# Causal mask of the transposed scores: from a TensorE product to a GpSimd integer multiply

## What was changed

In units 2 and 3 the `b` steps no longer add the mask. Behind each exponential GpSimd multiplies the last 256 key-query columns of each head in `probs`, read as 32-bit integers, by an integer tile `keep` of zeros and ones, in place. That is one instruction a `b` step: 8 of 128x512 (unit 2) and 16 of 128x256 (unit 3). The `av` steps of these units wait for that multiply in place of the exponential. On GpSimd the multiplies stand in the same ORDER as its roots and row operations. The mask tile is loaded in two transfers, and only half of it is cast to bf16.

```diff
+MASKED_B = {s: i + 1 for i, s in enumerate(s for s in ORDER if kind(s) == "b" and LAYER[s[1]] == 1)}
...
-        causal = sb("causal", [P, 4 * P], BF16)
+        causal = sb("causal", [P, 2 * P], BF16)
+        keep = sb("keep", [P, 2 * P], I32)
...
-                sp.dma_start(masks[:, :], ins["masks"]).then_inc(mask_in, 16)
+                sp.dma_start(masks[:, 0:2 * P], ins["masks"]).then_inc(mask_in, 16)
+                sp.dma_start(keep[:, :], ins["keep"]).then_inc(keep_in, 16)
...
-                pool.tensor_copy(causal[:, :], masks[:, :]).then_inc(masks_ready, 1)
+                pool.tensor_copy(causal[:, :], masks[:, 0:2 * P]).then_inc(masks_ready, 1)
...
+                def hide_later(step):
+
+                    _, u, g, n = step
+                    if LAYER[u] != 1:
+                        return
+                    if step == FIRST_MASKED:
+                        pool.wait_ge(keep_in, 16)
+                    at, wide = b_at(u, n)
+                    slot = by_probs.index((u, g)) % PROB_SLOTS
+                    p = probs[slot][:, at:at + wide].rearrange("p (h n) -> p h n", n=head_cols(u))[:, :, head_cols(u) - 2 * P:].bitcast(I32)
+                    limit = keep[:, :].rearrange("p (o n) -> p o n", o=1).to_broadcast([P, wide // head_cols(u), 2 * P])
+                    wait(pool, "p_ready", step)
+                    pool.tensor_tensor(p, p, limit, ALU.mult).then_inc(done["p_masked"], 1)
...
-                do = {"k stack": keep_tails, "y": root, "norm": next_rows, "logits": exp_of_logits, "top two": exp_of_gap,
+                do = {"k stack": keep_tails, "b": hide_later, "y": root, "norm": next_rows, "logits": exp_of_logits, "top two": exp_of_gap,
...
-                                masked = LAYER[u] == 1 and c >= KEY_TILES[u] - 2
                                 last = pe.matmul(to, key_rows(u)[:, g, j, c * P:(c + 1) * P], q_stack[u][:, g, :],
-                                                 start=i == 0 and c == 0, stop=not masked, skip_group_check=True)
-                            if LAYER[u] == 1:
-                                last = pe.matmul(dst[:, (i + 1) * wide - 2 * P:(i + 1) * wide], ident16[:, :], causal[:, 2 * P:],
-                                                 start=False, stop=True, skip_group_check=True)
+                                                 start=i == 0 and c == 0, stop=True, skip_group_check=True)
...
-                    wait(pe, "p_ready", ("b", u, g, len(b_items(u)) - 1))
+                    if LAYER[u] == 1:
+                        pe.wait_ge(done["p_masked"], max(MASKED_B["b", u, g, n] for n in range(len(b_items(u)))))
+                    else:
+                        wait(pe, "p_ready", ("b", u, g, len(b_items(u)) - 1))
```

More of the change, by code:

```diff
@@ L176 @@
 FIRST_A, LAST_A = ({s[1:3]: s for s in order if kind(s) == "a"} for order in (ORDER[::-1], ORDER))
+FIRST_MASKED = next(s for s in ORDER if kind(s) == "b" and LAYER[s[1]] == 1)
+MASKED_B = {s: i + 1 for i, s in enumerate(s for s in ORDER if kind(s) == "b" and LAYER[s[1]] == 1)}
 FIRST_SELF = next(s for s in ORDER if kind(s) == "a" and LAYER[s[1]] == 1)
@@ L294, in build @@
         bank = [ctx.enter_context(nc.psum_tensor(f"bank{i}", [P, S], F32)) for i in range(8)]
-        first_in, second_in, third_in, x_late, late_w, patterns_in, ident_in, mask_in, vec_in, key_mask_in, xres_in, expert_in, gate_in = (
-            sem(n) for n in ("first_in", "second_in", "third_in", "x_late", "late_w", "patterns_in", "ident_in", "mask_in", "vec_in",
+        first_in, second_in, third_in, x_late, late_w, patterns_in, ident_in, mask_in, keep_in, vec_in, key_mask_in, xres_in, expert_in, gate_in = (
+            sem(n) for n in ("first_in", "second_in", "third_in", "x_late", "late_w", "patterns_in", "ident_in", "mask_in", "keep_in", "vec_in",
                              "key_mask_in", "xres_in", "expert_in", "gate_in"))
@@ L308, in build @@
         names = ("proj_ready hi_done lo_done q_stack_ready q_stacked k_stack_ready k_kept_low k_kept_high v_ready v_kept a_ready a_taken "
-                 "max_ready max_added b_ready p_ready av_done o_kept turned recip_step normed back_ready "
+                 "max_ready max_added b_ready p_ready p_masked av_done o_kept turned recip_step normed back_ready "
                  "turned_kept y_ready y_added var_ready rstd_ready z_ready xt_ready xt_kept x_step x_new "
@@ L1157, in causal_masks @@
     later = [np.where(keys[None, :] > own[:, None], np.float32(LOW), np.float32(0)) for keys in (own, other)]
-    return np.ascontiguousarray(np.concatenate(later + [m.T for m in later], axis=1))
+    return np.ascontiguousarray(np.concatenate(later, axis=1)), np.ascontiguousarray(np.concatenate(
+        [np.where(m.T < 0, np.int32(0), np.int32(1)) for m in later], axis=1))
 def kernel(**inputs):
@@ L1193 @@
         third = np.concatenate([tails, wv, wo], axis=1)
+        later, keep = causal_masks(parity)
         maps.append({**shared, "x": np.ascontiguousarray(x), "x_rest": np.ascontiguousarray(x.T[:, 2 * P:]),
                      "first": np.ascontiguousarray(first), "second": np.ascontiguousarray(second), "third": np.ascontiguousarray(third),
-                     "key_mask": np.ascontiguousarray(a["mask_BxS2_ik0"][b]).reshape(1, CTX), "masks": causal_masks(parity)})
+                     "key_mask": np.ascontiguousarray(a["mask_BxS2_ik0"][b]).reshape(1, CTX), "masks": later, "keep": keep})
     nc = _bacc.Bacc("TRN2", target_bir_lowering=False, num_devices=CORES)
```

## The program it belongs to

```python
scores = jnp.einsum('bqhd,bkhd->bhqk', Q, Kp) / jnp.sqrt(jnp.float32(HD))
if causal:
    mask = jnp.tril(jnp.ones((Sq, Sk), bool))
    scores = jnp.where(mask, scores, -jnp.inf)
a = jax.nn.softmax(scores, axis=-1)
o = jnp.einsum('bhqk,bkhd->bqhd', a, V)
```

## Where the time went without the edit

| | |
|---|---|
| time, median of 3 runs | 150.53 us (150.3 to 151.06) |
| profiled execution, slowest core's span | 150.3 us (cores 147.7 to 150.3) |
| TensorE products busy | 137.1 us, 91% |
| VectorE busy | 88.1 us, 59% |
| ScalarE busy | 86.2 us, 57% |
| GpSimd busy | 35.1 us, 23% |
| mask products of the transposed scores (L1005) | 32, 9.1 us busy |
| exponentials (L503) | 64, 32.6 us busy |

### One profiled run, no edit

How to read it: one execution, slowest core, us unless ns; L and a number is a source line. 1 busy time by engine, 2 the same in 40 slices (tenths; PEclk the granted TensorE clock), 3 DMA queues, 4 the chain that set the end, 5 groups by cost and what they waited for, 6 DMA issues and landing times.

```text
span 150.3 us, 3439 instructions; the slowest of 8 cores (147.7 to 150.3 us)
## 1 busy us (share of the span) xinstructions
PE 137.1 (91%) x1260; PEld 109.0 (73%) x1260; DVE 88.1 (59%) x276; ACT 86.2 (57%) x213; POOL 35.1 (23%) x56
## 2 busy tenths in 40 slices
PE   6977998999999999999999999978899999889980
PEld 2536986667475687866889988645798798789980
DVE  2844798758459896769994461335435623626353
ACT  3663575847578446826557745525793867266440
POOL 8936992000400204000012000033005000361001
PEclk9995599999999999999999999999999999999999
DMA  5289799950000000000000000000000000000000
GB/s 85 64 147 329 162 276 296 291 166 10 0 0 4 0 0 2 4 0 0 0 7 0 0 4 0 4 0 0 0 7 0 4 0 0 0 21 1 0 2 17
DMA packets 4658, 7.16 MB, mean 48 GB/s; under 512 B 665, under 2 KB 2210, under 8 KB 4642
## 3 DMA queue, kind: packets, MB, share of 16 engines
q1 hardware_dynamic: 4496, 6.91, 17.3%
q10 hardware_dynamic: 146, 0.03, 0.1%
HBM read 6.81 MB, written 0.13 MB: 46 GB/s over the span
## 4 chain that ended last, share of the span: by engine, by line
PE 58%; DVE 13%; issue 11%; ACT 7%; DMA 5%; POOL 3%; SPq 1%; POOLq 0%; DVEq 0%
PE bank L1002 11%; PE bank L961 9%; PE bank L1022 8%; PE bank L1081 6%; PE bank L911 5%; PE bank L1099 3%; DMA second<-in_second 3%; DMA ident<-in_ident 2%; PE bank L897 2%; PE bank L1005 2%; DVE neg_max L718 2%; PE bank L968 2%; POOL rstd L600 2%; ACT v_self L539 2%; DVE k_ctx L698 1%
## 5 line engine op out<-in xcount | busy, mean ns | idle before, releaser
L503 ACT ACTIVATE probs<-bank 128x512 f32<-128x512 f32 (+2 forms) x64 | 32.6, 530 | 24.5 <-PE bank L1005 13.2
L718 DVE TENSOR_REDUCE neg_max<-bank 128x2 fp32r<-128x308 f32 (+3 forms) x64 | 36.4, 595 | 14.8 <-PE bank L961 11.9
L600 POOL TENSOR_TENSOR rstd<-var_eps,minus_half 128x1 f32<-128x1 f32 (+1 forms) x6 | 3.6, 607 | 69.0 <-DVE var_eps L766 69.0
L1081 PE MATMUL bank<-x_t,w 128*128 128x128 f32 x128 | 16.8, 280 | 0.6 <-ACT x_t L525 0.5
L1081 PEld LDWEIGHTS bank<-x_t,w 128*128 128x128 f32 x128 | 15.3, 192 | 1.5 <-ACT x_t L525 0.7
L961 PE MATMUL bank<-k_ctx,q_stack 128*128 128x462 f32 (+2 forms) x48 | 14.6, 374 | 0.6 <-DVE neg_max L718 0.5
L1002 PE MATMUL bank<-q_stack,k_self 128*128 128x128 f32 x96 | 15.1, 285 | 0.0
L1002 PEld LDWEIGHTS bank<-q_stack,k_self 128*128 128x128 f32 x96 | 13.3, 194 | 0.4
L1022 PE MATMUL bank<-probs,v_ctx 128*32 128x256 f32 (+1 forms) x256 | 13.3, 331 | 0.0
L1002 PE MATMUL bank<-q_stack,k_ctx 128*128 128x256 f32 (+1 forms) x64 | 12.2, 300 | 0.5 <-DVE q_stack L725 0.4
L539 ACT ACTIVATE hidden_own<-bank,cols 128x128 f32<-128x128 f32 x32 | 8.9, 372 | 5.0 <-PE bank L1081 5.0
(11 more groups left out here) (148 smaller groups left out, 243.1 us busy)
## 6 DMA issues: line engine op xcount, KB each, us to landing
w<-in_e_w SPq DMA_DIRECT2D x1, 2048.0 KB, 16.6
rows<-in_rows SPq DMA_DIRECT2D x1, 704.0 KB, 11.3
w<-in_w SPq DMA_DIRECT2D x1, 512.0 KB, 6.0
masks<-in_masks SPq DMA_DIRECT2D x1, 256.0 KB, 6.2
x<-in_x SPq DMA_DIRECT2D x1, 256.0 KB, 7.1
second<-in_second SPq DMA_DIRECT2D x1, 192.0 KB, 4.3
third<-in_third SPq DMA_DIRECT2D x1, 192.0 KB, 2.5
first<-in_first SPq DMA_DIRECT2D x1, 144.0 KB, 2.4
```

The costliest lines, as they stand in the source:

```text
L503: act.activation(probs[slot % PROB_SLOTS][:, at:at + wide], bank[B_BANKS[nth_b[step[1:]] % 2]][:, 0:wide], ACT.Exp, scale=SCALE).then_inc( ...
L718: dve.tensor_reduce(to, src, AX.X, ALU.max, negate=True).then_inc(done["a_taken"], 1)
L1081: last = pe.matmul(dst[:, c * P:(c + 1) * P], w1[:, e, c * P:(c + 1) * P], x_t[NL][:, P * t:P * (t + 1)], start=True, stop=True)
```

## On the chip

New time over old: 1.031, so slower.

The changed kernel takes 155.21 us (154.85 to 155.59 us) beside 150.8 us of the kernel before: a ratio of 1.031, 95% interval 1.026 to 1.035, or 4.4 us more by the medians. The forecast was 152.7 us, 2.2 us more. Some executions of a kernel are slow ones, some per cent longer with a lower granted clock on some cores; the ratios and intervals compare the others alone. The profiled execution took 155.08 us, with a span of 153.3 us on its slowest core (the cores 151.9 to 153.3 us).

The account below looks back on a forecast made before the run. From about 55 to 92 us the chain of waits runs along almost always busy TensorE; GpSimd's multiplies delay products with V. Sum: 150.5 - 2.6 + 2.8 + 0.7 + 1.3 = 152.7 us, range 150.7 to 155.6 us (8 in 10).

Parts of the forecast that it names:

- What the mask products cost: TensorE, about 55 to 92 us: at most 24 mask products of 0.125 us come back, 3.0 us, counted as 2.6 us saved.
- The first place: Behind the root ending at 57.24 us: exponentials queue on GpSimd, product with V at 65.8 not 62.80 us, 2.8 us lost.
- the 0.2 us that the forecast took off for slack: At the product with V behind the root ending at 57.24 us: 0.2 us of its delay was slack, leaving 2.8 us lost.
- The second place: Unit 2's last product with V waits some 1.1 us more; 0.7 us is lost, as VectorE holds the chain there.
- The third place: Root ending at 78.17 us stands ahead of two masks: 79.6 us in place of 78.31 us, 1.3 us lost.

## Looking back

### Why the direction was right and the size was not

**The main cause.** Four multiplies of GpSimd that stand right behind the square root of unit 1's residual cost 3.4 of the 4.6 us that were lost: with these four masks alone put back on TensorE, the stretch from that root to the root of unit 3's residual fell from 45.5 to 42.1 us (40.9 us in the kernel before), and the time from 3.1% to 1.1% over that of the kernel before. They act in two ways at once. They keep GpSimd busy, so that the two multiplies that the first causal product with V needs end late; and they hold up VectorE's normalising operations, which read SBUF beside them. Another 1.3 us is the wait behind the root of unit 2's residual. TensorE's mask products were worth only 0.86 us, not the 2.6 us that the forecast counted as saved, and that is the largest error of its sum.

**What the mask products cost (the step that failed most).** The prediction took the 0.12 to 0.13 us that each product holds in the chain of waits as what its removal gives back, 24 times, cut to 2.6 us. With the products removed and nothing put in their place, so that the transposed scores had no causal mask, the work from the root of unit 1 to that of unit 3 was 0.86 us shorter. In unit 3 it happens twice in a row that two score products of `a` steps (L961 before, L979 after) are followed by two `b` steps. The chain of the kernel before, cut behind the first time, and then that of the changed kernel for both:

```profile
83.98 0.29 PE bank L961 x2
84.27 0.53 PE bank L1002 x4
84.80 0.12 PE bank L1005
84.93 0.40 PE bank L1002 x4
85.33 0.12 PE bank L1005
```

```profile
87.01 0.47 PE bank L979 x2
87.48 1.05 PE bank L1019 x8
88.53 0.34 PE bank L979 x2
88.86 1.02 PE bank L1019 x8
89.88 0.22 PE bank L997 x2
```

Before, from 83.98 us to the next step at 86.93 us, this takes 2.95 us with four mask products (L1005); after, from 87.01 to 89.88 us, it takes 2.87 us with none. Four products of 0.12 us gave back 0.08 us. Eight transposed score products (L1019) take 1.05 us, 0.13 us each, where the four behind a mask product had taken 0.40 us, 0.10 us each. The products of the `a` steps between them became slower too, 0.81 us for four in place of 0.57 us. Each transposed score product needs its own 128x128 float weights; eight such loads in a row took 1.01 us. The reading is that a mask product with its 256 columns gave the next load time to run beside it, so that without it the same time shows as slower score products. That the loads set the pace is read from these durations; no run changed the weights alone. Elsewhere a product was worth more: 0.19 us came back in the 6.3 us behind the root of unit 1, and 0.28 us in the 0.7 us behind that of unit 2.

**The first place, the queue behind the root.** The prediction had GpSimd, in program order, finish the sixth multiply at 65.8 us on the clock of the trace before, 9.3 us behind the root, where the product with V had started 6.3 us behind it: 2.8 us lost. With the queue alone at work (either the normalising operations taken off SBUF or the clock held up) the product started 9.11 us behind the root, 2.8 us later than before. The integer multiply took 1.27 us for 512 and 0.73 us for 256 elements, what the float rows gave. This step was right, with one size met by chance: the queue ended 0.2 us sooner than forecast, and the 0.2 us that the forecast took off for slack was not there at the start of this product (the next product with V came 3.08 us behind it in place of 3.36 us, so some slack showed only there).

**What was missed there.** In the changed kernel the product started 10.0 us behind the root, 0.9 us later still, on two cores 10.9 us. The prediction priced the multiplies only as a queue and put their effect on VectorE, and the clock behind a wait, at nothing. The chain for it: the two normalising operations of VectorE took 2.50 us together in place of 0.60 us, beside multiplies of 1.26 us each. When their source was moved to PSUM they took 0.73 us together beside the same multiplies. By the Trainium skill, "SBUF — State Buffer", section "Who interferes with whom", VectorE and GpSimd share one pair of ports under a lock, which a VectorE copy or tensor-scalar from SBUF in its two-port mode must hold for its whole length; whoever starts first keeps the other out. The trace agrees in so far as each of the two operations ended 0.08 us behind the end of a multiply; that they ran in the two-port mode no run here shows. Nor does the trace show GpSimd kept out in its turn: the four multiplies took 4.94 us beside the slow operations and 4.98 us beside those that read PSUM. TensorE was idle for 2.7 us by that, its granted clock then went from 1.00 to 0.50 (1.2 GHz) and was back at 1.00 only by 64 us of the trace, where the idle time had ended at 58.1 us. From the transposes behind that idle time to the end of the last exponential the work took 5.3 us, where it had taken 4.1 us before, 1.2 us longer though its mask products were gone. With dummy products in the idle time, and the slow operations kept, the clock stayed at 1.00 there, the same work took 3.75 us, and the 0.9 us was back. So port and clock are worth 1.9 + 1.2 us on their own path, and 0.9 us above the queue; taking only one away leaves the other or the queue.

**The second place.** The prediction gave 0.7 us to the wait of unit 2's last product with V. The stretch up to it, from unit 2's first product with V, grew by just 0.7 us (the wait itself was 0.9 us), but the stretch behind it, up to the root of unit 2's residual, shrank by 0.8 us. That shorter stretch, 7.67 us, stands in every run with that multiply, and 8.38 to 8.44 us in those without it. VectorE's key copies and row maxima ran through the wait, and set the next root; the wait was not a loss, and the prediction, which had named VectorE as holding the chain there, should have priced it at nothing.

**The third place.** The prediction had two multiplies behind the root of unit 2's residual, 1.3 us lost: measured 1.3 us (0.70 to 2.01 us from the root to the product with V), also with only unit 3's masks on GpSimd.

**The sum.** Forecast 2.8 + 0.7 + 1.3 - 2.6 = 2.2 us. Measured against the kernel before, stretch by stretch, 3.7 - 0.1 + 1.3 - 0.3 = 4.6 us. Against the kernel without any mask the waits show by themselves: 3.9 us in the first place, nothing in the second and 1.6 us in the third, 5.5 us in all where the forecast had 4.8 us; less the 0.86 us of the products this gives the 4.6 us. So of the 2.4 us between forecast and measurement, 1.7 us is the saving that was too large, and 0.7 us the waits: the 0.9 us of port and clock is in them, less the 0.7 us of the second place. The saving had a second fault. A product removed ahead of a wait that GpSimd ends gives nothing back, as the wait then grows by as much; beside the kernel before only the 0.3 us of the last stretch is seen as time saved.

### What to carry to other kernels

The share of the chain that a product holds is not what its removal saves: look at the weight loads of its neighbours, and leave the products out once to see. Before work goes to an idle engine that runs in program order, line up what will stand ahead of each result in its queue, as one square root ahead of four multiplies decided this case, and ask which VectorE operations with SBUF operands will run beside it. A wait on TensorE may be paid twice, by a lower clock behind it (here always after 2.7 us, on some cores after 1.5 us, once after 1.0 us), so price the wait and what follows.

### What the runs showed of the hardware beyond that

- GpSimd's 32-bit integer multiply, in place and with a broadcast second input, costs the same as its float operations: 1268 ns for 128x512 and 732 ns for 128x256, beside 1283 ns for a float add of 128x512.
- A VectorE tensor-scalar of 128x128 floats took 0.34 us alone (0.60 us for two in a row) and up to 1.30 us beside a row of GpSimd multiplies with an SBUF source; from PSUM two took 0.73 us, with no wait.
- TensorE's clock fell to 0.50 behind idle times of 2.7 and 2.8 us on all eight cores, in the changed kernel and with the residual rows in PSUM. Behind the idle time of 1.5 us in unit 3 it fell on two of eight cores with only unit 3's masks on GpSimd, on two with four masks put back on TensorE, on three with the residual rows in PSUM, and on none in the changed kernel or with the dummy products. Behind one of 1.0 us, with the dummy products in, it fell on one of eight.
- The slowest core of eight carries the kernel, and one idle time does not cost all cores the same: in the changed kernel the work from the root of unit 1 to that of unit 3 took 45.5 us on six cores and 46.4 us on two.
